# Transposes of the identity into unread banks in TensorE's instruction list

**Profiler page.** The page is one execution under the profiler, slowest core; times in us unless marked ns, Lnnn a source line. Parts: engine busy times, 40 slices in busy tenths (PEclk is TensorE's granted clock), DMA queues, the critical chain, the costliest instruction groups (busy, mean ns, idle before and its releaser), DMA issues.

```text
span 326.8 us, 9952 instructions
## 1 busy us (share of the span) xinstructions
PE 267.3 (82%) x3518; PEld 246.9 (76%) x3518; DVE 216.8 (66%) x622; ACT 190.9 (58%) x584; POOL 192.0 (59%) x209
## 2 busy tenths in 40 slices
PE   0057888999999999985307999998999999999940
PEld 0056777888888888864207999998999999999940
DVE  1577999798989897573665877889765444444310
ACT  1218787989898989882203544555776555555510
POOL 5678557677777565327036365547766666663450
PEclk9999999999999999999555999999999999999995
DMA  3671003513533131312713132333742224431000
GB/s 84 218 306 35 19 26 104 150 43 114 155 100 107 38 101 30 104 33 84 271 45 104 13 59 46 55 59 65 210 90 46 51 46 60 60 50 19 2 1 0
DMA packets 18288, 26.20 MB, mean 80 GB/s; under 512 B 6560, under 2 KB 14464, under 8 KB 18240
## 3 DMA queue, kind: packets, MB, share of 16 engines
q1 hardware_dynamic: 10944, 17.29, 16.3%
q0 software_dynamic: 7296, 8.28, 13.5%
HBM read 19.64 MB, written 7.01 MB: 82 GB/s over the span
## 4 chain that ended last, share of the span: by engine, by line
PE 57%; DVE 11%; POOL 9%; ACT 9%; issue 7%; DMA 3%; DVEq 0%; POOLq 0%; ACTq 0%
PE bank L1094 21%; PE bank L1335 20%; ACT probs L510 6%; PE bank L1117 3%; PE bank L1088 3%; PE bank L1135 3%; POOL xn L382 2%; POOL rstd L374 2%; PE bank L1089 2%; DMA h<-in_word,ids_sb 2%; POOL xn L391 2%; DVE negmax L787 2%; POOL h L357 2%; DVE t_lo L728 1%; ACT probs_t L519 1%
## 5 line engine op out<-in xcount | busy, mean ns | idle before, releaser
L459 POOL DMA_INDIRECT out<-y,idx_out x34 | 55.5, 1633 | 48.2 <-DVE y L1042 45.2
L1335 PE MATMUL bank<-e,stage 128*128 x408 | 73.9, 331 | 1.6 <-DVE yb L1038 1.6
L597 ACT ACTIVATE stage<-bank,b_sb 128x128 f32<-128x128 f32 x204 | 56.8, 368 | 22.4 <-PE bank L1094 22.4
L1335 PEld LDWEIGHTS bank<-e,stage 128*128 128x128 f32 x408 | 65.5, 191 | 2.1 <-issue 2.1
L1094 PE MATMUL bank<-xg_hi,w 128*128 128x128 f16 x612 | 62.1, 222 | 0.0
L1094 PE MATMUL bank<-xg_lo,w 128*128 128x128 f16 x408 | 60.2, 222 | 0.0
L510 ACT ACTIVATE probs<-bank,negmax 128x128 f32<-128x128 f32 x192 | 53.7, 408 | 4.1 <-DVE negmax L787 4.0
L1094 PEld LDWEIGHTS bank<-xg_hi,w 128*128 128x128 f16 x612 | 52.9, 99 | 0.4
L1038 DVE TENSOR_TENSOR yb<-bank,b_sb 128x192 f32<-128x192 f32 x34 | 12.2, 357 | 49.6 <-PE bank L1335 47.5
L577 ACT ACTIVATE xg_hi<-bank 128x256 f16<-128x256 f32 x34 | 13.1, 384 | 52.9 <-PE bank L1089 52.9
L447 POOL DMA_INDIRECT xg<-xrows,idx_in x34 | 35.5, 1044 | 14.1 <-issue 9.4
(11 more groups left out here) (199 smaller groups left out, 655.0 us busy)
## 6 DMA issues: line engine op xcount, KB each, us to landing
w_f<-in_wexp SPq DMA_DIRECT2D x8, 768.0 KB, 4.5
e<-in_wexp SPq DMA_DIRECT2D x8, 576.0 KB, 4.6
out<-h SPq DMA_DIRECT2D x16, 96.0 KB, 1.7
xrows<-xn SPq DMA_DIRECT2D x16, 96.0 KB, 1.7
stage<-in_wqkvp SPq DMA_DIRECT2D x2, 576.0 KB, 4.3
b_sb<-in_b SPq DMA_DIRECT2D x1, 768.0 KB, 4.4
xg<-xrows,idx_in POOLq DMA_INDIRECT x34, 2.9
out<-y,idx_out POOLq DMA_INDIRECT x34, 3.6
```

Of the source, the lines that this page charges most:

```text
L459: pool.indirect_dma_start(out=out, out_offset=bass.IndirectOffsetOnAxis(ap=idx_out[:, o:o + 1], axis=0), in_=y[:, o % YB, :], in_offset=No ...
L597: ins = act_e.activation(act[:, par, f * P:(f + 1) * P], bank[:, 2 * par + half, (f % 3) * P:(f % 3 + 1) * P], ACT.Gelu, bias=b1_sb[:, ds( ...
L1335: ins = pe.matmul(to, act[:, 1 - par, c * P:(c + 1) * P], wide(e_2[:, ds(found[o], 1), c * D:(c + 1) * D]), start=(c == 0), stop=(c == FC ...
```

**Starting point.**

| what | before |
|---|---|
| median of 3 | 329.1 us |
| profiled execution: time, span | 328.67 us, 326.8 us |
| TensorE busy | 267.3 us (82%) |
| VectorE busy | 216.8 us (66%) |
| ScalarE busy | 190.9 us (58%) |
| GpSimd busy | 192.0 us (59%) |
| mean granted TensorE clock | 0.95 |

**Task.**

```python
h = _L0_tok_ref(x, mask, ...)                       # 16 x 128 rows of 192
h = h + _L0_attn_ref(_layernorm(h), w_qkv, w_proj, b_proj)
h = h + _L0_ffn_ref(_layernorm(h), Wsc, bsc, W1c, b1c, W2c, b2c, Wsu, bsu, W1u, b1u, W2u, b2u)

def _L0_ffn_ref(hidden_states, ...):
    pc = softmax(h @ Wsc + bsc);  route_c = argmax(pc)
    dropped = _drop_mask(route_c, max(pc), capacity)   # rank within the expert >= N / 4
    common = _expert_mix(h, route_c, W1c, b1c, W2c, b2c, 4) * scale_c
    pu = softmax(h @ Wsu + bsu);  route_u = argmax(pu)
    unique = _expert_mix(h, route_u, W1u, b1u, W2u, b2u, 4) * scale_u
    return common + dropped * unique
```

**Modification.** A helper `keep_busy(n)` puts n transposes of the 128x128 identity (single precision) into TensorE's list, into banks 0 and 1 in turn, whose contents nothing reads at that time. They wait for nothing and nothing waits for them, but the list is worked through in order. 14 stand ahead of the transposes of the last sequence's normalised rows (`second_t`), 14 ahead of the wait for the counts, 44 between the counts and the inversion, 34 behind the inversion, and 8 in the first tile, between its own rows and the transposes of the second tile's. Nothing is removed.

```diff
+            def keep_busy(n):
+
+                for k in range(n):
+                    pe.transpose(bank[:, k % 2, 0:P], ident[:, :], ident[:, :])
+
             def second_t(n):
 
+                if n == NT - 1:
+                    keep_busy(14)
                 if within(n, NT):
                     pe.wait_ge(s_xn2, n + 1)
...
+            keep_busy(14)
             pe.wait_ge(s_ohx, 1)
             counts(ohx, s_pre)
+            keep_busy(44)
             invert(0)
+            keep_busy(34)
 
             pe.wait_ge(s_esplit, 2 * E)
...
                     lookup(mybir.EngineType.PE, found, TC + 3 * (t - TC + 5), 3)
+                if t == 0:
+                    keep_busy(8)
                 if t + 1 < TT:
                     rows_t(t + 1)
```

**Estimate beforehand.** TensorE was taken to bound the kernel there by its halved clock, not its share of time; 0.35 (inversion) + 1.5 (first tile) - 0.3 (last rows) = about 1.6 us saved, giving 327.5 us, range 325.7 to 329.6 us.

**Effect.** Change in run time: +0.31%.

The changed kernel takes 329.42 us (median of 20, 328.57 to 330.69); the kernel before, on the same chip in the same rounds, 328.72 us (median of 20, 327.55 to 329.22). The ratio is 1.0031 with a 95% interval of 1.0019 to 1.0043: slower by 0.3%, about 1.0 us by the ratio and 0.7 us between the medians. No execution lay at the median: ten took 328.57 to 329.17 us and ten 329.67 to 330.69 us, and the profiled one, with 330.56 us and a span of 328.6 us, is one of the longer ten.

A forecast was written before the change was run, and what follows sets the result against it.

The forecast's parts named there:

- the balance put on the first 14: Ahead of the last rows: transposes outlast the 0.67 us wait, faster transposes and logits give some back; net loss near 0.3 us.
- its own two cases: First 14: at full clock the 0.8 us delay is about given back; at half, up to 2.2 us lost, about 1 regained.
- About 1 regained: Last rows, 14 at half clock: about 1 us of the up to 2.2 us lost returns through faster transposes and logits.
- the sum: 0.35 us at the inversion plus 1.5 in the first tile minus 0.3 at the last rows: about 1.6 us saved.
- The gain: Full clock saves about 0.35 us at the inversion and 1.5 us in the first tile's transposes and matmuls.
- The way to a slower time that the prediction named: Clock already down at the first 14 (1.2 us net); expert-number reading ends after the gather (2 us more): about 330.4 us.

**Why the prediction was wrong.**

The main cause: the 14 transposes put ahead of the last sequence's rows run at half clock, 3.23 us in the profiled execution, and start rows that are ready 2.70 us late; that costs more than the full clock gives back in the first expert tile. With these 14 alone the kernel is 0.59% slower (0.41 to 0.77%), 1.9 us; with only these 14 left out it is 0.24% faster (0.08 to 0.39%); with both groups of 14 left out and the rest kept 0.30% faster (0.19 to 0.41%), 1.0 us; with all of it 0.31% slower. The prediction said 327.5 us, 1.6 us faster than its base of 329.1; the change came out at 329.42 against 328.72.

- **The step that failed** was the balance put on the first 14: "I expect something in between, a loss near 0.3 us", between full clock and half. They cost 1.8 us (from 327.91 us with only them left out, ratio 0.9976, to the whole change, 1.0031). The prediction had the price at half clock (2.9 us of transposes against a wait of 0.67 us, 2.2 us lost), and it had read from the profile before that the clock falls at about 154.4 us, just ahead of the place of the 14; it then weighed the two clocks against each other instead of taking the low one. Even halfway between its own two cases, nothing lost at full clock and 1.2 us net at half, lies 0.6 us and not 0.3.
- **The wait itself was shorter than the 0.67 us that was read.** A low clock also stretches the work ahead of the wait: in the run without the 14s, where the clock fell earlier than in the profile before, 0.16 us of that wait were left. There the low clock alone did not delay the last rows (0.00 us), but it would have left the 14 almost no wait to hide in.
- **"About 1 regained" at half clock did not come.** That needed the clock to be back by the last logits. Behind the 3.23 us of transposes the last rows still took 0.42 us each and the logits 0.57, as long as the logits before the change, and the clock was full only from about 164 us on. The Trainium skill, "TensorE: Matmul & The Clock Gate", section "Part 1: The HAM clock gate", says that "the default state is throttled, and activity releases the throttle"; the trace agrees in direction, but the release came behind both groups of 14, too late for the work they were to help.
- **The second 14, ahead of the counts, had no term in the sum.** They take 3.23 us against a wait of 1.92 us. With the first 14 left out and these kept, the counts start 0.95 us and the inversion 0.64 us late in the trace; in the times it is 0.2 us (327.91 against 327.74 us), within the measurement.
- **The gain was right in kind and too large.** Predicted were 1.5 us in the first tile and 0.35 us at the inversion, 1.85 us; the run without the 14s shows 1.08 us at the second tile and 1.0 us in the time. The first tile's 30 matmuls did go from 3.20 to 1.68 us in the changed kernel, but TensorE then waits 1.02 us for VectorE's threshold table. The prediction let that table move up by some 0.8 us; in the run without the 14s it ends at 177.14 us against 177.63, which is 0.55 us earlier counted from the same transpose in both. The 16 matmuls that read it, restarted behind that wait, take 0.63 us on the chain instead of 0.46. The inversion's 16 matmuls went from 0.69 to 0.57 us only, and the gathered rows came 0.05 us earlier, not 0.35.
- **The way to a slower time that the prediction named was half right.** That the clock would be down when the first 14 start was so in both profiled executions that had these 14 without further filler ahead of them; the net cost it put on that, 1.2 us, was still too small. That reading the 19 expert numbers, which stands in TensorE's list behind the 34 transposes, would hold the first gathered rows was not so: those rows still waited 0.31 us for their DMA, and without the 14s they started 172.33 us into the span, against 172.32 before.
- **The time moved less in the median than in the profile** (0.7 us against 1.9 us, 330.56 against 328.67). Of the 20 executions after the change, ten with a mean granted clock of 0.981 to 0.982 took 328.57 to 329.17 us, and ten with 0.967 to 0.976 took 329.67 to 330.69 us; the profiled one has 0.967. In its trace the clock is at half for some 13.6 us around the routing stage and some 8 us behind the last matmuls; a mean of 0.981 leaves room for about 12.4 us in all, so, as an estimate, 4 to 5 us around the stage. Where those lie is not known, as no such execution was profiled; that the clock comes back within the 14s there is argued and not shown. Even these ten are not faster than the kernel before. That the clock decides was shown another way: with 16 further transposes filling the three waits ahead, the profiled execution kept the full clock, the same 14 took 1.73 us, the last rows started only 0.60 us late, and the three executions with that clock took 326.89 to 327.19 us.

**What to carry to other kernels.**

Filler on an in-order engine is free only where it ends before the work behind it is ready, and it has to be priced at the clock that the trace shows at its place: here 14 transposes were 3.23 us in a wait of 0.67, while 44 in a wait of 7.13 us cost nothing even when they started slow and took 7.46. Put it into the long waits ahead of the work that is to run fast, not into the short ones between dependent steps. A higher mean clock is not the aim: with the whole change it rose from 0.950 to 0.967 in the profiled executions, and the time grew. And what the faster clock can give is bounded by the next engine in the chain: the first tile's matmuls became 1.5 us shorter, and behind them stood a new wait of 1.0 us for VectorE.

**What the runs showed of the hardware that had not been expected.**

- The granted clock does not fall at the same place in every execution. Over the same list of TensorE work it fell near 154.4 us in the profiled execution before (mean 0.59 in the window from 154 to 156 us) and soon after 150 us in the one after (0.54 in the window from 150 to 152 us), there ahead of the first added instruction. In three of the runs it fell between these two: at about 151.8 us without the 14s (0.95 in 150 to 152 us), 153.0 us with the first 14 alone (0.76 in 152 to 154 us) and 152.4 us without the first 14 (0.61 in 152 to 154 us). The Trainium skill, "TensorE: Matmul & The Clock Gate", section "Part 1: The HAM clock gate", says of the rise that its point varies by about 500 ns from run to run; no run here measures that of the rise alone. The falls measured here spread over some 4 us.
- 14 single-precision transposes back to back, 3.23 us of busy engine, did not bring the clock back in the profiled executions that began them at half clock. In the run without the 14s it came back within the 44, with no other work on TensorE (0.50 in the window from 162 to 164 us, 0.64 in the next, 1.00 in the one behind).
- TensorE's reading of the 19 expert numbers, behind 34 transposes in its list, delayed nothing that the trace shows. VectorE, which reads the same numbers, is idle 2.1 us ahead of its first weight copy, in the profile before (2.12 us) as in the one after (2.10 us), for no releaser that the profile names; that the reading is the reason is not shown.
